# Moving the skip term of a state-space layer from diagonal matmuls to GpSimd, with a new order of the first stage

## The chip, the cores and the metric

The kernel runs on one core of one Trainium2 chip. A core has five engines with queues of their own: TensorE (PE, matmuls; the profile shows its weight loads apart as PEld), VectorE (DVE), ScalarE (ACT), GpSimd (POOL) and SyncE (SP, which here issues nearly all DMAs). Each engine runs its instructions in the order in which they are written, and waits at a semaphore where one is asked for. The metric is the device time of one execution in microseconds.

## The reference, cut to what matters

Two layers follow one another on 2048 tokens of width 512 (4 sequences of 512).

The first is a Mamba-2 layer with a residual. Its core, for 64 heads of 16 channels and chunks of 128 tokens:

```
z, xBC, dt = layernorm(x) @ W_in + b_in          # 1024 + 1280 + 64 columns
xBC        = silu(causal_conv(xBC, 4 taps))      # per channel
x, B, C    = xBC                                 # 1024, 128, 128 columns
dt         = clip(softplus(dt + dt_bias), 0.001, 0.1)
cum        = cumsum(-exp(A_log) * dt)            # in a chunk, per head
L[l, s]    = exp(cum[l] - cum[s]) for s <= l     # per head
y          = ((C B^T) * L) @ (x * dt)            # inside the chunk
           + exp(cum) * (C @ state)              # from the chunks before
           + D * x                               # the skip term
y          = y * silu(z);  y = y * rsqrt(mean(y*y)) * norm_w
x2         = x + y @ W_out + b_out
```

The second is a mixture of experts on layernorm(x2): 32 experts of inner width 256, 4 per token, chosen by a gate of `xn @ gate_w.T` (logits, a choice of two of four groups, then of four experts), at most 128 tokens per expert here, and a shared expert of width 512 that every token passes. The output is x2 plus both.

## The kernel before, in words

**First stage (`mamba_stage`, lines 226 to 1330).** The 2048 tokens are 16 chunks of 128; four chunks make a sequence. Channels lie on partitions for the projections: `project` multiplies tiles of W_in with the turned, normalized chunk (`xnT`). The x part (1024 channels) is eight tiles of 128, in three groups of 3, 3 and 2 tiles (`project_x`, `convolve_x`, `silu_x` with group 0, 1, 2). Heads are handled in four pieces of 16: for piece q the tile `L[:, q]` (128 x 2048) is filled from memory with the cumulative sums, turned into decays by ScalarE (`differences`, `decays`), multiplied by the masked C B^T (`masked`), and used by TensorE (`diagonal`). The name `masked(n, q)` stands on two engines: pieces 0, 1 and 2 on VectorE (L793), piece 3 on GpSimd (L515).

`diagonal(n, q)` (from L1176) writes two tiles of y, each in four strips of 32 partitions, which run side by side in the array. For each tile it first multiplies a diagonal matrix `dD` (the D values, made once by `head_gains`, L981) with x (L1194, four products), and then adds the eight products of L with the scaled x, `xd` (L1201). `add_diag` adds the result to the carried part of y, `gate_y` multiplies by silu(z), `project_out` (L1245) multiplies by W_out. The running state `S` is decayed on GpSimd (`decay_state`, L499), extended by `state` (L1235) and `add_state`, and read by `carry` (L1220) for the next chunk. The first chunk of a sequence has no carried part (`carried(n)` false), the last needs no state (`kept(n)` false).

The order is written by hand: every engine has a `step(s)` that calls its functions for several chunks at once, and the same step runs for s = -3 to 19. What one function waits for is written in it as `wait(semaphore, count)`. Eight PSUM banks are shared out by the constants in L59 to L61.

**Second stage (`moe_stage`).** For each chunk c TensorE turns the normalized rows (`turn_xn`, L1973), forms the logits (L1983), and runs the shared expert: `gate` and `up` (L2011), `down` (L2039). The logits of four chunks make a batch; ScalarE takes their tanh (L1643), and VectorE chooses experts and places for the batch (L1744 to L1826). GpSimd scatters the rows to the experts' places (L1607). Ten chunks' shared expert (`EARLY`) runs beside that, six after the experts. Experts follow (L2107, L2120, L2129), and GpSimd scatters their rows back (L1624). At the end `combine` (L1937) loads the four made rows of each token and sums them by weight with VectorE, one chunk after the other in `ORDER`, two chunks interleaved; for the last six chunks it also adds `down`'s result from PSUM (L1946), and `down` of a later chunk waits for that.

## Time and profile before

| what | value |
|---|---|
| median of three runs | 1038.92 us (1038.02 to 1042.76) |
| profiled execution | 1039.78 us |
| its span, first to last instruction | 1037.4 us |
| busy in the span: PE, PEld, DVE | 978.7, 812.7, 763.7 us |
| busy in the span: ACT, POOL | 567.0, 240.2 us |
| mean granted TensorE clock | 0.978 |

The profiled execution took 2.4 us more than its span, and 0.9 us more than the median. The first stage fills the span up to about 625 us, the choice of experts with the early shared expert the time to about 770 us, the experts that to about 963 us, and the weighted sum the rest. PE is busy for 94% of the span, but a share of the span says little where stages differ: in the first stage ask which engine has no gap, and in the others which wait ends last. Times of single instructions overlap a little in the timeline (an instruction is listed from its start to the landing of its last result), so the time that one takes in its queue is read as the distance from its start to the start of the next.

### The profile page before, as it was taken

To read this page: it belongs to the slowest core of one execution; us is meant where nothing else is said; L and a number is where in the kernel's file an instruction comes from. 1 tells how busy PE (TensorE), PEld (TensorE's weight loads), DVE (VectorE), ACT (ScalarE), POOL (GpSimd) and SP (SyncE) were. 2 spreads that over 40 slices of the span, in tenths; PEclk is the share of its full clock that TensorE was granted. 3 is DMA by queue.
4 is the path that set the end of the run, shared out by engine and by line. 5 is a ranking of instruction groups with operands and counts; after the bars stand their busy time and mean duration, and the time that the engine had idled before them with its cause. 6 is when DMAs were issued, how large, how long until landed. Compare 5 with 4: busy or idle time off the path is not lost. (4 is left out here: it accounts for less than half of the span.)

```text
span 1037.4 us, 23434 instructions
## 1 busy us (share of the span) xinstructions
PE 978.7 (94%) x9050; PEld 812.7 (78%) x9050; DVE 763.7 (74%) x1946; ACT 567.0 (55%) x1454; POOL 240.2 (23%) x214
## 2 busy tenths in 40 slices
PE   5988999999999999999999777899999999999996
PEld 4977878887888888788878547878878888888773
DVE  6899999999999999999999963886422222222488
ACT  1698697889779887978897921110002222222000
POOL 2022313212231222222122310476701111111000
PEclk9999999999999999999999988999999999999998
DMA  9752654464565356445634808735269999964686
GB/s 316 284 184 87 235 190 175 173 245 138 179 221 212 139 187 245 160 171 205 232 144 165 265 15 325 271 143 189 67 235 326 365 350 356 359 213 160 228 350 243
DMA packets 91705, 226.86 MB, mean 219 GB/s; under 512 B 12738, under 2 KB 29198, under 8 KB 81098
## 3 DMA queue, kind: packets, MB, share of 16 engines
q1 hardware_dynamic: 83056, 211.66, 56.6%
q0 software_dynamic: 7680, 13.31, 3.4%
q8 instruction: 71, 1.16, 0.4%
q10 hardware_dynamic: 858, 0.40, 0.1%
q14 instruction: 40, 0.33, 0.1%
HBM read 174.81 MB, written 62.65 MB: 229 GB/s over the span
## 5 line engine op out<-in xcount | busy, mean ns | idle before, releaser
L599 ACT ACTIVATE L<-L,cum_s 128x128 f32<-128x128 f32 x1024 | 310.6, 392 | 9.6 <-DMA L<-cum_rows 9.4
L1105 PE MATMUL bank<-xnT,win 128*128 128x131 f32 (+1 forms) x2304 | 274.6, 278 | 1.1 <-DVE cvx L765 1.1
L1105 PEld LDWEIGHTS bank<-xnT,win 128*128 128x128 f32 x2304 | 267.3, 193 | 6.3 <-issue 6.3
L609 ACT ACTIVATE L<-L 128x2048 f32<-128x2048 f32 x64 | 121.8, 1903 | 0.1
L1245 PE MATMUL bank<-wout,y 128*128 128x512 f32 x256 | 117.2, 601 | 1.9 <-DVE y L911 1.9
L759 DVE SCALAR_TENSOR_TENSOR cvx<-bank,hw,cvx 128x128 f32<-128x128 f32 x384 | 112.6, 345 | 5.1
L1918 DVE SCALAR_TENSOR_TENSOR tg<-tg,bank 128x256 f32<-128x256 f32 x32 | 13.5, 421 | 136.5 <-ACT tg L1693 136.5
L793 DVE TENSOR_TENSOR L<-L,cbm 128x2048 f32<-128x2048 f32 x48 | 110.2, 2297 | 2.8 <-ACT L L609 2.8
L515 POOL TENSOR_TENSOR L<-L,cbm 128x2048 f32<-128x2048 f32 x16 | 74.1, 4632 | 99.2 <-ACT L L609 99.2
L1245 PEld LDWEIGHTS bank<-wout,y 128*128 128x128 f32 x256 | 47.7, 192 | 54.8 <-issue 52.5
L1201 PE MATMUL bank<-L,xd 128*32 128x128 f32 x2048 | 81.2, 277 | 0.0
L2120 PEld LDWEIGHTS bank<-m_xnT,w1s 128*128 128x128 f32 x512 | 62.1, 192 | 15.8 <-issue 15.8
L1624 POOL DMA_INDIRECT made_rows<-win,dest x32 | 31.1, 972 | 180.8 <-ACT win L1688 175.7
L2039 PE MATMUL bank<-sd,hT 128*128 128x512 f32 x128 | 62.3, 632 | 9.6 <-DVE w3s L1946 6.9
L1649 ACT ACTIVATE tg<-bank 128x512 f32<-128x512 f32 x16 | 9.6, 597 | 107.9 <-PE bank L2011 107.9
L1693 ACT ACTIVATE tg<-bank 128x256 f32<-128x256 f32 x32 | 12.3, 385 | 100.2 <-PE bank L2120 100.2
L2120 PE MATMUL bank<-m_xnT,w1s 128*128 128x128 f32 x512 | 62.4, 275 | 0.8 <-ACT m_xnT L1681 0.8
L2120 PE MATMUL bank<-m_xnT,w3s 128*128 128x128 f32 x512 | 62.4, 275 | 0.0
L661 ACT ACTIVATE thx<-cvx 128x384 f32<-128x384 f32 (+1 forms) x48 | 23.2, 484 | 68.6 <-DVE cvx L849 63.8
L2129 PE MATMUL bank<-w2s,hT 128*128 128x512 f32 x128 | 60.2, 593 | 0.0
L1201 PEld LDWEIGHTS bank<-L,xd 128*32 128x32 f32 x2048 | 59.9, 112 | 0.3
L2120 PEld LDWEIGHTS bank<-m_xnT,w3s 128*128 128x128 f32 x512 | 59.7, 192 | 0.0
(251 smaller groups left out, 1564.9 us busy)
## 6 DMA issues: line engine op xcount, KB each, us to landing
L<-cum_rows SPq DMA_DIRECT2D x64, 1024.0 KB, 6.5
made_rows<-zeros SPq DMA_DIRECT2D x16, 1024.0 KB, 6.4
w1s<-in_L_ffn_w SPq DMA_DIRECT2D x32, 512.0 KB, 4.7
w3s<-in_L_ffn_w SPq DMA_DIRECT2D x32, 512.0 KB, 6.7
w2s<-in_L_ffn_w SPq DMA_DIRECT2D x32, 512.0 KB, 7.4
w1s<-made_rows SPq DMA_DIRECT2D x16, 1024.0 KB, 7.1
slot_rows<-zeros SPq DMA_DIRECT2D x16, 520.0 KB, 3.9
win<-slot_rows SPq DMA_DIRECT2D x32, 260.0 KB, 5.6
```

The costliest lines, as they stand in the source:

```text
L515: nc.gpsimd.tensor_tensor(piece, piece, cbm[:, n % 2:n % 2 + 1, :].to_broadcast([P, PH, P]), ALU.mult).then_inc(m_rd[q], 1)
L599: ins = nc.scalar.activation(row, row, ACT.Relu, scale=-1.0, bias=cum_s[:, n % 2, q * PH + h:q * PH + h + 1])
L609: nc.scalar.activation(L[:, q, :, :], L[:, q, :, :], ACT.Exp, scale=-1.0).then_inc(l_rd[q], 1)
L759: ins = nc.vector.scalar_tensor_tensor(out=out[:, t, :], in0=tap(t, j), scalar=w, in1=out[:, t, :], op0=ALU.mult, op1=ALU.add)
L793: nc.vector.tensor_tensor(piece, piece, cbm[:, n % 2:n % 2 + 1, :].to_broadcast([P, PH, P]), ALU.mult).then_inc(m_rd[q], 1)
L1105: ins = nc.tensor.matmul(into[:, t * wide:(t + 1) * wide], win[:, k, c0 + t * P:c0 + (t + 1) * P], xnT[:, n % 2, k, HALO - halo:HALO + P], ...
L1201: ins = nc.tensor.matmul(into[g * STRIP:(g + 1) * STRIP, :], xd_flat[:, n % 2, at:at + STRIP], L[:, q, h % PH, :], start=False, stop=(j == ...
L1245: ins = nc.tensor.matmul(bank[OUT][:, :], y[:, k, :], wout[:, k, :], start=(k == 0), stop=(k == KI - 1))
L1624: nc.gpsimd.indirect_dma_start(out=made_dram, out_offset=bass.IndirectOffsetOnAxis(ap=dest[:, e % 4:e % 4 + 1], axis=0), in_=ob(e), in_off ...
L2039: ins = nc.tensor.matmul(bank[down_bank(c)][:, :], hT[:, c % 2, f, :], sd[:, f, :], start=(f == 0), stop=(f == KS - 1))
L2120: ins = nc.tensor.matmul(bank[GUE[e % 2]][:, b + f * P:b + (f + 1) * P], w[:, e % NBUF, k, f * P:(f + 1) * P], xeT(e)[:, k, :], start=(k = ...
L2129: ins = nc.tensor.matmul(bank[DNE[e % 2]][:, :], hTe(e)[:, f, :], w2s[:, e % NBUF, f, :], start=(f == 0), stop=(f == KF - 1))
```

## The change

The skip term D*x is no longer accumulated by TensorE. GpSimd multiplies x by D for the whole chunk (`skip_gain`, 128 x 1024) into `dx`, which takes the place of `dD`, and, for chunks with a carried part, adds it to y in two halves (`add_skip`). `diagonal` loses its first four products per tile. `add_diag` now runs for every chunk: with no carried part it adds the PSUM bank to `dx`. GpSimd takes over the mask of piece 0 besides that of piece 3. The first of the four taps of the convolution of x group 2 (two tiles) goes from VectorE to ScalarE (`first_tap`). The steps of all five engines and the shares of the PSUM banks are written anew.

In the second stage the logits are formed as four partial products in four strips of 32 partitions (one for each quarter of the contraction), which ScalarE copies to SBUF (`take_parts`) and TensorE adds with a matrix of stacked identities (`add_parts`). The loads of the shared expert's up and down weights get a semaphore each, and down's is issued after one more batch of rows. `down_expert` of the last expert goes ahead of `up` of chunk 10. The late shared results are added to the base rows before the weighted sum (`add_late`), `down` waits for that instead of the finished sum, and the sum takes rows in other groups; `ORDER` swaps two chunks.

```diff
-XNT, DT, BC, CUM, CB, SQ, OUT = 6, 3, 2, 5, 4, 6, 7
-Z, X, XT = (1, 2), (7, 1, 6), (2, 0)
-OFF, ST, DIAG = (3, 2), (3, 4), (0, 5)
+XNT, DT, BC, CUM, CB, SQ, OUT = 5, 3, 3, 0, 4, 4, 7
+Z, X, XT = (5, 6), (6, 4, 2), (3, 1)
+OFF, ST, DIAG = (7, 1), (5, 5), (7, 0)
...
+            def skip_gain(n):
+                if here(n):
+                    for g in range(XG):
+                        wait(xs_rd[g], n + 1)
+                    wait(vset, 1)
+                    for h in range(2):
+                        wait(diag_ev[h], n)
+                    nc.gpsimd.tensor_tensor(dx[:, :, :], cvx[:, n % 2, :, :], over_heads(cols[:, D0:D0 + KI], P),
+                                            ALU.mult).then_inc(dx_rd, 1)
+            def add_skip(n, h):
+                if here(n) and carried(n):
+                    wait(off_ev[h], carries(n))
+                    wait(dx_rd, n + 1)
+                    half = slice(4 * h, 4 * h + 4)
+                    nc.gpsimd.tensor_tensor(y[:, half, :], y[:, half, :], dx[:, half, :], ALU.add).then_inc(yd_rd[h], 1)
...
             def step(s):
-                residual(s)
-                norm_root(s + 2)
...
+                residual(s - 1)
+                masked(s - 2, 0)
...
+            def first_tap(n):
+                if here(n):
+                    t0, t1 = GROUP[2], GROUP[3]
+                    wait(conv_set, 1)
+                    wait(x_ps[2], n + 1)
+                    wait(dx_rd, n - 1)
+                    wait(xT_ps[1], n - 1)
+                    for t in range(t0, t1):
+                        at = (t - t0) * (P + HALO)
+                        ins = nc.scalar.activation(cvx[:, n % 2, t, :], bank[X[2]][:, at:at + P], ACT.Identity,
+                                                   bias=hb[:, t:t + 1], scale=hw[:, t:t + 1])
+                    ins.then_inc(first_rd, 1)
...
             def add_diag(n, h):
-                if here(n) and carried(n):
-                    wait(off_ev[h], carries(n))
+                if here(n):
                     wait(diag_ps[2 * h + 1], n + 1)
-                    nc.vector.tensor_tensor(half_of(y, h), half_of(y, h), bank[DIAG[h]][:, :], ALU.add)\
-                        .then_inc(diag_ev[h], 1)
+                    if carried(n):
+                        wait(yd_rd[h], carries(n))
+                        skipped = half_of(y, h)
+                    else:
+                        wait(dx_rd, n + 1)
+                        wait(out_ps[h], n)
+                        wait(sq_rd[h], n)
+                        skipped = half_of(dx, h)
+                    nc.vector.tensor_tensor(half_of(y, h), skipped, bank[DIAG[h]][:, :], ALU.add).then_inc(diag_ev[h], 1)
...
             def diagonal(n, q):
...
-                        for g in range(STRIPS):
-                            nc.tensor.matmul(into[g * STRIP:(g + 1) * STRIP, :], dD[:, t, g * STRIP:(g + 1) * STRIP],
-                                             cvx[:, n % 2, t, :], start=True, stop=False)
...
-            sp.dma_start(su[:, :, :], shared_up.rearrange("(p k) f -> p k f", k=KH)).then_inc(sh_ld, 16)
-            sp.dma_start(sd[:, :, :], shared_down.rearrange("(k p) f -> p k f", p=P)).then_inc(sh_ld, 16)
+            sp.dma_start(su[:, :, :], shared_up.rearrange("(p k) f -> p k f", k=KH)).then_inc(su_ld, 16)
             load_batch(2)
+            sp.dma_start(sd[:, :, :], shared_down.rearrange("(k p) f -> p k f", p=P)).then_inc(sd_ld, 16)
...
+            def take_parts(b):
+                on.wait_ge(part_ps, b + 1)
+                on.wait_ge(lg_ps, b)
+                nc.scalar.activation(parts[:, :], bank[6][:, :], ACT.Copy).then_inc(part_rd, 1)
...
+            def add_late(c):
+                i = ORDER.index(c)
+                on.wait_ge(base_ld[i // 4], 16 * 4)
+                on.wait_ge(dn_ps, c + 1)
+                nc.vector.tensor_tensor(base_row(i), bank[down_bank(c)][:, :], base_row(i), ALU.add).then_inc(late_rd, 1)
...
             gated(10)
-            combine(0, 1)
+            combine(0)
+            combine(1)
             gated(11)
+            add_late(10)
             combine(2, 3)
+            combine(4)
...
             def logits(c):
...
-                    ins = nc.tensor.matmul(bank[6][:, j * EXPERTS:(j + 1) * EXPERTS], xnT(c)[:, k, :], gwT[:, k, :],
-                                           start=(k == 0), stop=(k == KH - 1))
+                    ins = nc.tensor.matmul(bank[6][k * EXPERTS:(k + 1) * EXPERTS, j * P:(j + 1) * P], gwT[:, k, :],
+                                           xnT(c)[:, k, :], start=True, stop=True)
...
+            def add_parts(b):
+                on.wait_ge(part_rd, b + 1)
+                wait_set()
+                for j in range(BATCH):
+                    ins = nc.tensor.matmul(bank[6][:, j * EXPERTS:(j + 1) * EXPERTS], parts[:, j * P:(j + 1) * P],
+                                           stack[:, :], start=True, stop=True)
+                ins.then_inc(lg_ps, 1)
...
             def down(c):
+                on.wait_ge(sd_ld, 16)
...
                 else:
-                    on.wait_ge(comb_rd, ORDER.index(c - 2) + 1)
+                    on.wait_ge(late_rd, c - 1 - EARLY)
...
             gate(EARLY)
+            down_expert(EXPERTS - 1)
             up(EARLY)
-            down_expert(EXPERTS - 1)
```

The new orders are best seen as the engines' queues. On TensorE, in the first stage at a chunk with a carried part, before: the last x projection, piece 0 of the diagonal products (tiles alternate between `dD` and `L`) and the cumulative sums.

```order
L1105 MATMUL bank7<-xnT,win 128x131 x12
L1194 MATMUL bank0<-cvx,dD 32x128 x4
L1201 MATMUL bank0<-L,xd 32x128 x8
L1194 MATMUL bank0<-cvx,dD 32x128 x4
L1201 MATMUL bank0<-L,xd 32x128 x8
L1152 MATMUL bank5<-tri,adt 64x128
L1155 MATMUL bank5<-adt,tri 128x64
```

The same place now, where two projections (x group 2, then B and C) stand ahead of piece 0:

```order
L1139 MATMUL bank2<-xnT,win 128x131 x8
L1139 MATMUL bank3<-xnT,win 128x131 x8
L1227 MATMUL bank7<-L,xd 32x128 x16
L1185 MATMUL bank0<-tri,adt 64x128
L1188 MATMUL bank0<-adt,tri 128x64
```

The two groups of `dD` products are gone, the sixteen products of a piece stand in a row, and the banks are others.

On GpSimd, one step of the first stage before (`rstd2` and `rstd` are roots of variances, `S` the state, `xb` the residual with its bias):

```order
L499 TENSOR_TENSOR S<-S,ecum 128x1024
L515 TENSOR_TENSOR L<-L,cbm 128x2048
L507 TENSOR_TENSOR rstd2<-vpe2,half_exp 128x1
L492 TENSOR_TENSOR xb<-x_in,bo 128x512
L479 TENSOR_TENSOR vpe<-mv,eps 128x1
L481 TENSOR_TENSOR rstd<-vpe,half_exp 128x1
```

One step now, with the second mask (the first `L` row), the two half additions to `y` and the product `dx`:

```order
L494 TENSOR_TENSOR xb<-x_in,bo 128x512
L536 TENSOR_TENSOR L<-L,cbm 128x2048
L501 TENSOR_TENSOR S<-S,ecum 128x1024
L522 TENSOR_TENSOR y<-y,dx 128x512 x2
L513 TENSOR_TENSOR dx<-cvx,cols 128x1024
L481 TENSOR_TENSOR vpe<-mv,eps 128x1
L483 TENSOR_TENSOR rstd<-vpe,half_exp 128x1
L528 TENSOR_TENSOR rstd2<-vpe2,half_exp 128x1
L536 TENSOR_TENSOR L<-L,cbm 128x2048
```

The queue has four rows more, two of them on `y`, for which VectorE waits.

On TensorE at the start of the second stage, before (`win` is the tile that holds rows, gate and shared-gate weights by then; `su` the shared up weights):

```order
L1973 MATMUL bank0<-ident,win 128x128 x4
L2011 MATMUL bank1<-first_xnT,win 128x128 x16
L1983 MATMUL bank6<-win,m_xnT 128x32 x4
L1973 MATMUL bank0<-ident,win 128x128 x4
L2011 MATMUL bank2<-first_xnT,su 128x128 x16
L1983 MATMUL bank6<-win,m_xnT 128x32 x4
L1973 MATMUL bank0<-ident,win 128x128 x4
L2011 MATMUL bank3<-first_xnT,win 128x128 x16
```

And now, down to the first product with `su`:

```order
L2027 MATMUL bank0<-ident,win 128x128 x4
L2074 MATMUL bank1<-first_xnT,win 128x128 x16
L2027 MATMUL bank0<-ident,win 128x128 x4
L2037 MATMUL bank6<-m_xnT,win 32x128 x4
L2074 MATMUL bank3<-first_xnT,win 128x128 x16
L2037 MATMUL bank6<-m_xnT,win 32x128 x4
L2027 MATMUL bank0<-ident,win 128x128 x4
L2047 MATMUL bank6<-stack,w2s 128x32 x4
L2074 MATMUL bank2<-first_xnT,su 128x128 x16
```

The second `gate` (into bank 3), the last logits of the first batch and their sum (`stack`) now stand ahead of the first `up`.

## Rows read from the trace of the kernel before

**Rows 1.** Windows: stretch, length, then busy us (instructions) by engine, clock, DMA share, GB/s.

```profile
200.00:300.00 100.00, 100.00 (x1129) 81.77 (x1128) 96.00 (x229) 89.31 (x243) 23.17 (x16) 1.00 0.52 185
300.00:400.00 100.00, 100.00 (x1069) 83.01 (x1068) 97.05 (x229) 87.28 (x236) 23.18 (x15) 1.00 0.49 181
600.00:640.00 40.00, 28.91 (x210) 22.53 (x211) 20.85 (x57) 5.37 (x8) 4.67 (x12) 0.78 0.38 137
```

**Rows 2.** Timeline of PE, one half of the diagonal products (start us, us, instruction).

```profile
317.48 0.43 PE L1194 MATMUL bank<-cvx,dD 128*32 128x128 f32 x8
317.73 0.62 PE L1201 MATMUL bank<-L,xd 128*32 128x128 f32 x16
318.16 0.40 PE L1194 MATMUL bank<-cvx,dD 128*32 128x128 f32 x8
318.38 0.62 PE L1201 MATMUL bank<-L,xd 128*32 128x128 f32 x16
```

**Rows 3.** Timeline of POOL: its mask, four chunks apart.

```profile
163.54 4.55 POOL L515 TENSOR_TENSOR L<-L,cbm 128x2048 f32<-128x2048 f32 x1 [5.04 <-ACT L L609]
307.19 4.55 POOL L515 TENSOR_TENSOR L<-L,cbm 128x2048 f32<-128x2048 f32 x1 [5.03 <-ACT L L609]
```

**Rows 4.** Timeline of DVE: a mask and the row after it, and first taps.

```profile
324.69 2.28 DVE L793 TENSOR_TENSOR L<-L,cbm 128x2048 f32<-128x2048 f32 x1
326.89 0.74 DVE L948 SCALAR_TENSOR_TENSOR x2o<-bank,rstd,xb 128x512 f32<-128x512 f32 x1
...
331.77 0.73 DVE L756 TENSOR_SCALAR cvx<-bank,hw,hb 128x128 f32<-128x128 f32 x2
```

**Rows 5.** Timeline of POOL: a 128x1024 product and a 128x512 sum.

```profile
300.22 1.93 POOL L499 TENSOR_TENSOR S<-S,ecum 128x1024 f32<-128x1024 f32 x1
...
327.78 1.28 POOL L492 TENSOR_TENSOR xb<-x_in,bo 128x512 f32<-128x512 f32 x1 [2.98 <-DVE x2o L948]
```

**Rows 6.** Timeline of DVE beside POOL's mask, and one row without.

```profile
308.75 2.67 DVE L759 SCALAR_TENSOR_TENSOR cvx<-bank,hw,cvx 128x128 f32<-128x128 f32 x9
...
570.92 0.68 DVE L831 SCALAR_TENSOR_TENSOR sz<-tz,sz 128x512 f32<-128x512 f32 x1
...
587.34 5.02 DVE L831 SCALAR_TENSOR_TENSOR sz<-tz,sz 128x512 f32<-128x512 f32 x1
```

**Rows 7.** Timeline of POOL at the same place as the last of these.

```profile
587.03 4.77 POOL L515 TENSOR_TENSOR L<-L,cbm 128x2048 f32<-128x2048 f32 x1 [5.77 <-ACT L L609]
```

**Rows 8.** Timeline of ACT: eight differences of 128x128.

```profile
307.02 2.43 ACT L599 ACTIVATE L<-L,cum_s 128x128 f32<-128x128 f32 x8
```

**Rows 9.** Timeline of PE: the second stage's start, and the first expert.

```profile
637.38 6.61 PE L2011 MATMUL bank<-first_xnT,su 128*128 128x128 f32 x32 [4.79 <-DMA sd<-in_L_ffn_shared_down]
643.83 0.98 PE L1983 MATMUL bank<-win,m_xnT 128*128 128x32 f32 x8
644.64 0.71 PE L1973 MATMUL bank<-ident,win 128*128 128x128 f32 x4
...
770.96 1.95 PE L2120 MATMUL bank<-m_xnT,w1s 128*128 128x128 f32 x16
```

**Rows 10.** Timeline of ACT: a 128x512 bank read, and tanh of the first logits.

```profile
631.27 0.60 ACT L1649 ACTIVATE tg<-bank 128x512 f32<-128x512 f32 x1 [4.60 <-PE bank L2011]
...
644.84 0.28 ACT L1643 ACTIVATE tl<-bank 128x128 f32<-128x128 f32 x1 [11.62 <-PE bank L1983]
```

**Rows 11.** Timeline of DVE: the first choice of experts begins.

```profile
645.15 0.23 DVE L1744 TENSOR_SCALAR score<-tl 128x128 f32<-128x128 f32 x1 [7.38 <-ACT tl L1643]
```

**Rows 12.** Timeline of PE: up of chunk 10, ahead of the last expert's down product.

```profile
957.93 3.74 PE L2011 MATMUL bank<-m_xnT,su 128*128 128x128 f32 x32
```

**Rows 13.** Timeline of DVE: the first weighted sums, and the last instruction.

```profile
975.07 5.39 DVE L1937 SCALAR_TENSOR_TENSOR w3s<-w1s,wk,w3s 128x512 f32<-128x512 f32 x8 [12.60 <-DMA w1s<-made_rows]
...
1034.28 0.69 DVE L1946 TENSOR_TENSOR w2s<-bank,w2s 128x512 f32<-128x512 f32 x1
```

**Rows 14.** Waits: PE's down product on the sum (us in total, times, longest).

```profile
PE bank L2039 <- DVE w3s L1946: 6.9, 2, 4.8
```

More of the change, by code:

```diff
@@ L745, in steplen, with convolve @@
                     nc.vector.tensor_tensor(adt[:, :], dts[:, n % 2, :], neg_a[:, :], ALU.mult).then_inc(adt_rd, 1)
-            def convolve(n, out, src, t0, tiles):
+            def convolve(n, out, src, t0, tiles, first=0):
                 def tap(t, j):
                     return src[:, t * (P + HALO) + j:t * (P + HALO) + j + P]
-                for j in range(TAPS):
+                for j in range(first, TAPS):
                     for t in range(tiles):
@@ L837, in convolve_x @@
                     wait(x_ps[g], n + 1)
[L838 to L839 removed]
+                    if g == 2:
+                        wait(first_rd, n + 1)
+                    wait(dx_rd, n - 1)
                     for h in range(t0 // 4, (t1 + 3) // 4):
                         wait(xT_ps[h], n - 1)
[L842 to L843 removed]
+                    convolve(n, cvx[:, n % 2, t0:t1, :], bank[X[g]][:, 0:(t1 - t0) * (P + HALO)], t0, t1 - t0,
+                             first=1 if g == 2 else 0).then_inc(xc_rd[g], 1)
             def silu_x(n, g):
@@ L1030, in step @@
-                add_diag(s - 2, 0)
-                take_z(s, 1)
+                convolve_bc(s)
+                add_state(s - 2, 1)
+                sum_squares(s - 2)
+                masked(s - 1, 2)
                 if s + 1 > 0:
                     normed(s + 1)
-                mask_cb(s - 1)
-                gate_y(s - 2, 0)
+                silu_bc(s)
+                mean_square(s - 2)
+                if s == CHUNKS + 1:
+                    early_gate()
+                    early_normed()
@@ new lines, in step @@
+                convolve_x(s, 1)
+                dt_in(s + 1)
+                carried_y(s - 1, 1)
+                carried_y(s - 1, 0)
+                convolve_x(s + 1, 0)
+                silu_x(s, 0)
+                decay_weights(s)
+                add_diag(s - 1, 1)
+                steplen(s + 1)
+                if s == CHUNKS:
+                    early_stats()
+                masked(s - 1, 1)
+                silu_z(s - 1, 0)
+                take_z(s, 0)
+                silu_x(s, 1)
@@ L1061, in _ @@
+                silu_z(s, 1)
+                if s + 2 > 0:
+                    stats(s + 2)
+                gate_y(s - 1, 1)
+                add_diag(s - 1, 0)
+                silu_x(s, 2)
+                gate_y(s - 1, 0)
+                take_bs(s)
+                mask_cb(s)
             nc.vector.memset(xd[:, 0, :, :], 0.0).then_inc(xd_zero, 1)
@@ L1294, in step @@
                 diagonal(s - 1, 1)
+                if s == CHUNKS:
+                    early_gate()
                 project_z(s + 1, 1)
-                project_x(s + 1, 1)
+                state(s - 1, 1)
+                project_out(s - 1, 0)
+                state(s - 1, 0)
+                turn_x(s, 1)
+                sum_columns(s - 1)
+                turn_x(s, 0)
+                project_out(s - 1, 1)
+                turn_xn(s + 2)
+                diagonal(s, 2)
             def early_turns():
@@ L2088, in _ @@
             logits(15)
+            down(4)
+            add_parts(3)
             up(5)
-            down(4)
             gate(6)
```

332 lines of the change are left out of this document (149 added, 183 removed).

## The prediction, written before the changed kernel ran

> **What bounds the kernel now.** I read the windows first, then the timeline of one chunk on each engine, then the waits and the chain of the second stage.
>
> The windows show two engines at their limit in the first stage: between 200 and 400 us TensorE has no free microsecond in either 100 us, VectorE is busy for 96.0 and 97.1, ScalarE for 89.3 and 87.3, GpSimd for 23.2 in each [rows 1]. GpSimd's mask, which stands once in each chunk, comes again four chunks later after 307.19 - 163.54 = 143.65 us, so a chunk takes 35.91 us on average [rows 3]. TensorE fills that, and VectorE, with the few hundredths between dependent instructions, very nearly does. Relieving one of them alone would bring little; this change relieves both. From 600 us the first stage drains: TensorE is busy for 28.9 of 40 us, at a mean granted clock of 0.78 [rows 1].
>
> The second stage begins with a stall: the first `up` product waits 4.79 us for the down weights, which it doesn't use, because both loads share a semaphore, and then takes 6.61 us [rows 9]. Behind it in the queue stand the last logits of the first batch; ScalarE's tanh has waited 11.62 us for them [rows 10], and VectorE begins to choose experts at 645.15 [rows 11]. From the first expert on (770.96) [rows 9] TensorE works without gaps until the last one. In the last part VectorE waits 12.60 us for the first made rows and starts to sum at 975.07; its last instruction starts at 1034.28 [rows 13], and TensorE's down products wait 6.9 us for sums [rows 14].
>
> **Part 1: TensorE in the first stage.** A `dD` group starts 0.25 and 0.22 us ahead of the `L` group behind it (317.48 to 317.73, 318.16 to 318.38) [rows 2]. A chunk has eight: 8 x 0.235 = 1.88 us, and 16 chunks 30.1 us. Its busy rows say more, since they overlap; the distance of starts is what the queue gives back. Nothing is added here, so a chunk's floor on TensorE becomes 35.91 - 1.88 = 34.03 us.
>
> **Part 2: does another engine become the bound?** VectorE loses a mask, 326.89 - 324.69 = 2.20 us, and two first taps, 0.73 us [rows 4], and gains an `add_diag` pair in the four chunks with no carried part: a 128x512 row is about 0.7 us [rows 6], so 8 x 0.7 / 16 = 0.35 us a chunk. From 35.91 at most that leaves 35.91 - 2.93 + 0.35 = 33.33 us, 0.7 under TensorE's floor. ScalarE was busy for (89.31 + 87.28) / 200 x 35.91 = 31.7 us a chunk and gains two 128x128 taps, 2 x 2.43 / 8 = 0.6 us [rows 8]: 32.3. GpSimd was busy for 8.3 us a chunk and gains a mask of 4.55 [rows 3], a 128x1024 product (1.93 by the nearest row, 2.3 at the mask's rate per element) and, in 12 of 16 chunks, two 128x512 sums of 1.28 each [rows 5], 1.9 on average: 16.9 us, half of the period. By sums TensorE stays the bound, with VectorE 2% behind it.
>
> **Part 3: does the order let it be reached?** GpSimd now stands between instructions of other engines: `add_diag` waits for its sums, `diagonal` for its second mask. I laid one chunk out in the new queues, adding up the distances of starts that the old rows have for the same instructions; positions below are such sums from the start of a step. In VectorE's queue, about 33.4 us long, the new sums on `y` have to fit between the two `carried_y` (ending at 18.6 and 19.2 us) and `add_diag` at 23.5: 2.56 us fit beside the three-tile convolution that lies there (2.67 us for its nine later taps, rows 6, and 1 us for the first). The mask of piece 3 falls beside scalings that read PSUM, that of piece 0 beside two convolutions, `skip_gain` beside the next chunk's first convolution. In TensorE's queue the tightest places are `state` (waits for `add_state` of the other half, since both halves now share a bank), `project_out` (after `gate_y`) and piece 1 of the diagonal (after VectorE's mask): each comes out 0.1 to 0.3 us after what it waits for. So the order can run at TensorE's floor, with nothing to spare; a hand-off late by 0.25 us in a chunk costs 4 us in 16. I take 26 of the 30.1 us. What is queued behind a late `state` is `project_out` and with it the whole next step.
>
> What GpSimd does beside VectorE is the uncertain price. The convolutions ran undisturbed beside GpSimd's mask (2.67 us for nine, rows 6, while the mask of 307.19 took its usual 4.55) [rows 3]. But the product of two SBUF tiles (`silu_z`) that came 0.3 us after a mask began took 5.02 us instead of 0.68 [rows 6], and ended 0.6 us after that mask [rows 7]: it was held, for 4.34 us. So a collision costs between 0 (a PSUM operand) and 4.34 us, and the new queues have more rows that can collide.
>
> [...]
>
> **Part 4: fill and drain.** The steps reach `project_out` half a step earlier than before, so less is left when the last projection ends; but in the last chunk the mask of piece 0 costs 4.55 instead of 2.28 us and the sums on y come in series (2 x 1.28), with no projection to hide them. I count -3 and +4 as bounds and take 0.
>
> **Part 5: the choice of experts.** `up` no longer stands, with its 4.79 us wait and 6.61 us, ahead of the last logits of batch 0. TensorE was free for it at 637.38 - 4.79 = 632.59. In its place come `gate` (3.7 us, as a full-speed group of 32 in rows 12), two shorter logits, a turn, ScalarE's copy of a bank (0.6) [rows 10] and the sum (0.8, as the old logits: 644.64 - 643.83) [rows 9]. Tanh then ends near 638.3 instead of 645.1: 6.8 us earlier. In batch 1 the sum stands behind a turn that needs rows VectorE makes just before it chooses, so 0.8 us is lost. The logits themselves fall from 0.81 to about 0.25 us (four strips side by side, as a `dD` group): for the five chunks whose logits come when TensorE is the bound 2.8 us less, minus two sums of 0.8. Together 6.8 - 0.8 + 1.2 = 7.2; I take 7. Bounds: 3 if the rows that VectorE waits for from memory pace it, 11.5 if the whole stall and the slow `up` vanish.
>
> **Part 6: the end.** The last expert's down product goes ahead of a 3.7 us group [rows 12], so the last scatter and the first load of made rows start 3.7 us earlier, and VectorE's first sum no longer waits for two rows. The waits of `down` on the sum (6.9 us) [rows 14] go, because the late rows are added first; of that about half was on the path. 3.7 + 3.3 = 7. Bounds: 3 if the 16 loads of 1 MB pace it, 10 if VectorE runs without a gap.
>
> **Sum.** 26 + 0 + 7 + 7 = 40 us. The profiled execution took 1039.8, so 999.8; it stands 0.9 us above the median of the runs, so I predict 999.
>
> **The rivals.**
> - *Hand-offs eat half of it.* Each chunk loses about 1 us more to late semaphores: stage one gives 10, the sum 24, the time 1015. For it: three places in TensorE's queue with 0.1 to 0.3 us of room. Against: before, two engines at 100 and 96% lived with as little.
> - *VectorE is held by short GpSimd rows.* Two holds of 1.28 us a chunk put VectorE at 33.33 + 2.56 = 35.9, the period of before. Only parts 5 and 6 remain: 1025. For it: the 5.02 us row; against: the new rows fall beside PSUM work in my layout.
> - *Slower: a mask is held or holds in every chunk.* One collision with a mask costs 4.34: 33.33 + 4.34 = 37.67, which is 1.76 over the old period, 28 us in 16 chunks, less the 14 of parts 5 and 6: 1053. It decides from 3.5 us of holds a chunk on (2.6 eat the gain, 0.9 more eat 14 us). For it: GpSimd has two masks now, and one late hand-off moves its whole queue. Against: its idle half lets it catch up in each chunk.
> - *The second stage gives nothing.* Loads pace both of its ends: 26 alone, 1013. For it: 12.60 us of waiting for made rows.
>
> **How the numbers follow.** Forecast 0.52 (its own range 985 to 1010); hand-offs 0.10; short holds 0.16; slower 0.08; second stage without gain 0.14. The range from 984 (30 + 3 + 11.5 + 10 less, never quite together) to 1026 takes in all but the slower case and parts of the tails. A difference under 0.5%, 5.2 us, can't be told from none here. Faster by more than that takes the first three and the last case, less a little for the upper tail: 0.87; within it 0.05; slower 0.08.
>
> **What would show it.** Right: between 150 and 450 us GpSimd's mask of piece 3 returns after 4 x 34.0 to 34.5 us; TensorE without gaps there; VectorE's products of two SBUF tiles at their old length; the first choice of experts 6 to 7 us earlier after the stage's start; the first sum 5 to 7 us earlier after the last expert, and no wait of `down` on a sum. Wrong: rows of 3 to 5 us on VectorE beside GpSimd's, TensorE waiting for `add_state` or a mask in each chunk, a period of 35 us or more.

## The result, and the profile after

The changed kernel takes 1005.57 us (median; 1004.94 to 1006.27), the kernel before 1040.16 in the same runs: a ratio of 0.965, 95% interval 0.960 to 0.970. The profiled span fell from 1037.4 to 1003.2 us, by 34.2, at the same mean clock (0.978). The forecast was 999, from a gain of 40. All times here and below are of executions in the faster of two states; one of before_both, of 1063.2 us, is left out.

Where the 34.2 us came from can be read off four instructions of each trace: the last `x2o` row of VectorE ends the first stage, the first product with `w1s` is the first expert, and the first product of the last such group the last expert. DVE and PE of before, then of after:

```profile
620.56 0.75 DVE L948 SCALAR_TENSOR_TENSOR x2o<-bank,rstd,xb 128x512 f32<-128x512 f32 x1 [1.56 <-PE bank L1245]
625.32 0.72 PE L1973 MATMUL bank<-ident,win 128*128 128x128 f32 x4 [1.60 <-PEq L1330]
949.07 1.95 PE L2120 MATMUL bank<-m_xnT,w1s 128*128 128x128 f32 x16
```

```profile
595.50 0.75 DVE L988 SCALAR_TENSOR_TENSOR x2o<-bank,rstd,xb 128x512 f32<-128x512 f32 x1 [1.36 <-PE bank L1272]
600.09 1.10 PE L2027 MATMUL bank<-ident,win 128*128 128x128 f32 x4 [2.57 <-PEq L1356]
920.16 1.95 PE L2188 MATMUL bank<-m_xnT,w1s 128*128 128x128 f32 x16
```

The rows at 625.32 and 600.09 are the second stage's first turn.

| stretch | before | after | gain | forecast |
|---|---|---|---|---|
| start to last `x2o` | 620.56 | 595.50 | 25.1 | 26 |
| from there to the first expert | 150.40 | 146.53 | 3.9 | 7 |
| first to last expert | 178.11 | 178.13 | 0 | 0 |
| last expert to the end of the span | 88.3 | 83.0 | 5.3 | 7 |

Windows of after: stretch, length, then busy us (instructions) of PE, PEld, DVE, ACT and POOL, clock, DMA share, GB/s.

```profile
200.00:300.00 100.00, 100.00 (x967) 82.23 (x966) 95.36 (x239) 92.59 (x248) 46.38 (x27) 1.00 0.66 208
300.00:400.00 100.00, 100.00 (x1000) 82.86 (x999) 96.64 (x239) 94.07 (x252) 47.78 (x26) 1.00 0.64 202
```

Beside [rows 1]: TensorE is still without a gap, VectorE as full as it was, ScalarE 5 points fuller, GpSimd at twice its work. A chunk takes less time now (34.16 us, below), so the same 96% of VectorE are 32.8 us a chunk instead of 34.7. The timeline of POOL in after (start us, us, instruction, idle before and its releaser):

```profile
163.15 4.56 POOL L536 TENSOR_TENSOR L<-L,cbm 128x2048 f32<-128x2048 f32 x1
...
300.42 4.56 POOL L536 TENSOR_TENSOR L<-L,cbm 128x2048 f32<-128x2048 f32 x1
...
306.17 4.54 POOL L536 TENSOR_TENSOR L<-L,cbm 128x2048 f32<-128x2048 f32 x1
311.78 2.52 POOL L522 TENSOR_TENSOR y<-y,dx 128x512 f32<-128x512 f32 x2 [1.07 <-DVE y L927]
325.84 2.14 POOL L513 TENSOR_TENSOR dx<-cvx,cols 128x1024 f32<-128x1024 f32 x1 [11.54 <-DVE cvx L890]
...
340.06 4.58 POOL L536 TENSOR_TENSOR L<-L,cbm 128x2048 f32<-128x2048 f32 x1
```

The row of 300.42 is the mask that [rows 3] showed: it comes back after 137.27 us in four chunks, 34.3 each, where it took 143.65. The `x2o` rows give the mean: from chunk 0 to chunk 12 they lie 409.9 us apart, against 431.0, so a chunk takes 34.16 and not 35.91 us. The second mask, the two sums and the product are the new work. Now the same kernel's VectorE and TensorE, at the places that the prediction spoke of:

```profile
306.99 2.67 DVE L799 SCALAR_TENSOR_TENSOR cvx<-bank,hw,cvx 128x128 f32<-128x128 f32 x9
309.70 1.03 DVE L805 TENSOR_TENSOR cvx<-cvx,lead 128x9 f32<-128x9 f32 x1
...
330.49 2.29 DVE L833 TENSOR_TENSOR L<-L,cbm 128x2048 f32<-128x2048 f32 x1
...
343.25 1.44 DVE L773 TENSOR_SCALAR dtm<-dtm 128x64 f32<-128x64 f32 x1
...
580.41 0.18 DVE L1030 BATCH_NORM_AGGREGATE m_mv<-stat 128x2 f32<-128x6 f32 x1
...
580.60 2.23 DVE L833 TENSOR_TENSOR L<-L,cbm 128x2048 f32<-128x2048 f32 x1
...
613.02 0.23 DVE L1782 TENSOR_SCALAR score<-tl 128x128 f32<-128x128 f32 x1 [0.99 <-ACT tl L1677]
...
940.19 6.14 DVE L1985 SCALAR_TENSOR_TENSOR w3s<-w1s,wk,w3s 128x512 f32<-128x512 f32 x8 [4.92 <-DMA w1s<-made_rows]
...
984.04 0.75 DVE L1985 SCALAR_TENSOR_TENSOR w2s<-w1s,wk,w2s 128x512 f32<-128x512 f32 x1 [2.92 <-DMA w1s<-made_rows]
```

```profile
582.88 1.93 PE L1227 MATMUL bank<-L,xd 128*32 128x128 f32 x32 [6.84 <-DVE L L833]
...
612.51 3.82 PE L2074 MATMUL bank<-first_xnT,su 128*128 128x128 f32 x32
...
623.95 5.37 PE L2103 MATMUL bank<-sd,hT 128*128 128x512 f32 x8 [1.76 <-DVE hT L1874]
...
742.03 1.95 PE L2188 MATMUL bank<-m_xnT,w1s 128*128 128x128 f32 x16
...
990.81 3.70 PE L2103 MATMUL bank<-sd,hT 128*128 128x512 f32 x8 [3.43 <-DVE hT L1874]
```

Four things are to be seen. VectorE's mask takes its old 2.29 us; between 200 and 500 us only two small rows are stretched, L805 and L773, and each ends when the GpSimd mask beside it ends (309.70 + 1.03 and 306.17 + 4.54; 343.25 + 1.44 and 340.06 + 4.58). In the drain TensorE waits 6.84 us for the last mask, which stands behind four statistics of the second stage in VectorE's queue. The choice of experts begins 613.02 - 600.09 = 12.9 us after the second stage's first turn, where it was 645.15 - 625.32 = 19.8 [rows 11], but the first expert comes only 3.7 us earlier, counted from that turn. And at the end TensorE, which waited for sums before [rows 14], waits for VectorE's `hT`.

### The profile page after: what moved, and what is told of

Read it like the earlier page. It is cut to its first block and busy times, and to the rows that moved or that the text cites. A ratio compares the mean times of both kernels' runs of the same rounds, so it can differ in the third digit from the quotient of the medians.

```text
span 1003.2 us, 21617 instructions
## 1 busy us (share of the span) xinstructions
PE 944.6 (94%) x8058; PEld 771.8 (77%) x8058; DVE 726.0 (72%) x1899; ACT 580.0 (58%) x1490; POOL 372.5 (37%) x270
## 5 line engine op out<-in xcount | busy, mean ns | idle before, releaser
L1139 PE MATMUL bank<-xnT,win 128*128 128x131 f32 (+1 forms) x2304 | 279.9, 279 | 0.0
L536 POOL TENSOR_TENSOR L<-L,cbm 128x2048 f32<-128x2048 f32 x32 | 145.8, 4558 | 3.9 <-ACT L L648 3.7
L1272 PE MATMUL bank<-wout,y 128*128 128x512 f32 x256 | 120.6, 616 | 7.4 <-DVE y L951 7.4
L513 POOL TENSOR_TENSOR dx<-cvx,cols 128x1024 f32<-128x1024 f32 x16 | 33.8, 2110 | 190.0 <-DVE cvx L890 190.0
L1227 PE MATMUL bank<-L,xd 128*32 128x128 f32 x2048 | 70.0, 278 | 12.0 <-DVE L L833 9.7
L833 DVE TENSOR_TENSOR L<-L,cbm 128x2048 f32<-128x2048 f32 x32 | 73.4, 2294 | 0.0
L1227 PEld LDWEIGHTS bank<-L,xd 128*32 128x32 f32 x2048 | 52.6, 110 | 21.7 <-DVE L L833 10.3
L2103 PE MATMUL bank<-sd,hT 128*128 128x512 f32 x128 | 59.7, 610 | 5.6 <-DVE hT L1874 5.2
```

Source lines behind the costliest of these rows:

```text
L536: nc.gpsimd.tensor_tensor(piece, piece, cbm[:, n % 2:n % 2 + 1, :].to_broadcast([P, PH, P]), ALU.mult).then_inc(m_rd[q], 1)
L833: nc.vector.tensor_tensor(piece, piece, cbm[:, n % 2:n % 2 + 1, :].to_broadcast([P, PH, P]), ALU.mult).then_inc(m_rd[q], 1)
L1139: ins = nc.tensor.matmul(into[:, t * wide:(t + 1) * wide], win[:, k, c0 + t * P:c0 + (t + 1) * P], xnT[:, n % 2, k, HALO - halo:HALO + P], ...
L1227: ins = nc.tensor.matmul(into[g * STRIP:(g + 1) * STRIP, :], xd_flat[:, n % 2, at:at + STRIP], L[:, q, h % PH, :], start=(j == 0), stop=(j ...
L1272: ins = nc.tensor.matmul(bank[OUT][:, :], y[:, k, :], wout[:, k, :], start=(k == 0), stop=(k == KI - 1))
L2103: ins = nc.tensor.matmul(bank[down_bank(c)][:, :], hT[:, c % 2, f, :], sd[:, f, :], start=(f == 0), stop=(f == KS - 1))
```

## The experiments

The theory to be tested: two engines bind the first stage, and the change works because it relieves both and finds GpSimd's new rows a place where they hold nobody; its rivals are that TensorE alone was the bound, that VectorE alone was, or that the order by itself made the gain. For every run the period is the mean from the `x2o` of chunk 4 to that of chunk 12, in the profiled execution. That is not the median one: it is the shortest of its kernel for before_dve, after_joint, after_downlast and after_oldsum, and the longest for first_new.

| kernel | median us (range) | ratio to before (95%) | period | first `x2o` | last `x2o` |
|---|---|---|---|---|---|
| before | 1040.2 | 1 | 35.91 | 110.3 | 620.6 |
| after | 1005.6 (1004.9 to 1006.3) | 0.965 (0.960 to 0.970) | 34.16 | 95.0 | 595.5 |
| before_pe | 1038.9 (1029.5 to 1041.6) | 0.995 (0.991 to 0.999) | 35.41 | 119.0 | 624.1 |
| before_dve | 1051.9 (1042.5 to 1056.0) | 1.010 (1.007 to 1.013) | 36.42 | 110.1 | 627.5 |
| before_both | 1055.5 (1044.0 to 1058.9) | 1.013 (1.009 to 1.017) | 36.50 | 116.5 | 637.8 |
| before_free | 1016.6 (1012.1 to 1023.0) | 0.978 (0.974 to 0.981) | 34.29 | 106.5 | 596.9 |
| after_mask_dve | 1018.8 (1014.6 to 1022.0) | 0.977 (0.970 to 0.984) | 35.08 | 95.0 | 608.1 |
| after_dt | 1006.8 (1005.0 to 1008.4) | 0.967 (0.965 to 0.969) | 34.27 | 94.3 | 596.4 |
| first_new | 1015.4 (1011.9 to 1018.0) | 0.975 (0.973 to 0.978) | 34.14 | 95.6 | 596.1 |
| after_joint | 1007.4 (1005.4 to 1010.0) | 0.969 (0.967 to 0.971) | | | 595.4 |
| after_downlast | 1011.3 (1009.9 to 1014.2) | 0.972 (0.970 to 0.974) | | | 595.6 |
| after_oldsum | 1009.3 (1006.0 to 1010.9) | 0.970 (0.968 to 0.973) | | | 595.7 |
| after_stats | 1003.6 (1000.9 to 1006.7) | 0.964 (0.961 to 0.966) | 34.15 | 94.8 | 592.3 |
| best | 1002.5 (1000.6 to 1004.6) | 0.963 (0.961 to 0.966) | 34.13 | 96.4 | 595.4 |

**One engine relieved, in the old order.** `before_pe` drops TensorE's diagonal products:

```diff
-                        for g in range(STRIPS):
-                            nc.tensor.matmul(into[...], dD[...], cvx[:, n % 2, t, :], start=True, stop=False)
...
-                                                       start=False, stop=(j == PAIR - 1))
+                                                       start=(j == 0), stop=(j == PAIR - 1))
```

> The kernel before without the diagonal products (the skip term D*x is left out of the result); nothing else is changed, VectorE keeps all its work. Theory (two engines bind the first stage, TensorE at 100% and VectorE at 96 to 97% of it): the 1.88 us a chunk can't be had, since VectorE's 34.7 us of a chunk and the hundredths between dependent instructions come next; the period falls to 34.9 to 35.5, and the time is 6 to 16 us shorter than before, 1024 to 1034. Rival (TensorE alone is the bound): the whole 1.88 a chunk, 28 to 30 us shorter, 1010 to 1012.

The period fell by 0.50 of the 1.88 us, and VectorE is what stops it, as `before_free` below bears out (windows of before_pe, columns as above):

```profile
60.00:80.00 20.00, 17.51 (x209) 15.38 (x212) 18.06 (x37) 20.00 (x54) 0.86 (x1) 0.84 0.62 240
80.00:100.00 20.00, 13.15 (x90) 12.60 (x83) 17.72 (x38) 10.61 (x31) 5.79 (x3) 0.76 0.28 95
...
200.00:300.00 100.00, 97.47 (x910) 78.97 (x909) 97.71 (x231) 88.19 (x240) 23.33 (x15) 1.00 0.52 186
```

TensorE has 2.5% of gaps now, VectorE is at 97.7%. The theory's period (34.9 to 35.5) is met, the rival's (34.0) is not. The time is not: the median fell by 1.3 us, and the ratio of 0.995 is 5 us. The 16 x 0.5 us were lost again in the fill, where the first `x2o` came 8.7 us later. Of these, 2.5 us stood already at the first cumulative sums, at a clock of 1.00 (24.21 us against 21.68 in before), 1.6 of them because TensorE's first load landed later. Another 4.3 are one row of VectorE, the one-time scaling of `wout`. DVE and POOL of before_pe, then of before:

```profile
87.12 7.51 DVE L987 TENSOR_SCALAR wout<-wout,cols 128x512 f32<-128x512 f32 x8
87.93 4.82 POOL L515 TENSOR_TENSOR L<-L,cbm 128x2048 f32<-128x2048 f32 x1 [6.88 <-ACT L L609]
```

```profile
83.44 3.25 DVE L987 TENSOR_SCALAR wout<-wout,cols 128x512 f32<-128x512 f32 x8
85.34 5.75 POOL L515 TENSOR_TENSOR L<-L,cbm 128x2048 f32<-128x2048 f32 x1 [6.40 <-ACT L L609]
```

One of the eight instructions took 4.74 us beside GpSimd's mask, the others 0.47 to 0.49; in before it was the mask that took longer. TensorE waited 6.85 us for the `y` behind that row, against 3.73. The rest, 1.9 us, comes with a lower clock: 0.84 and 0.76 from 60 to 100 us, where the kernel before had (windows of before)

```profile
60.00:80.00 20.00, 18.39 (x293) 16.36 (x292) 17.59 (x42) 19.62 (x51) 0.96 (x2) 1.00 0.78 270
80.00:100.00 20.00, 16.27 (x106) 13.72 (x105) 19.01 (x48) 16.61 (x46) 5.75 (x1) 0.91 0.20 65
```

The profiled execution took 1041.0 us; four of the ten took 1029.5 to 1030.7, and whether these were spared the held row is not shown.

`before_dve` gives the mask of piece 0 to GpSimd, and `before_both` does both:

```diff
                 rms_root(s - 1)
+                masked(s, 0)                      # GpSimd
...
                 scale_x(s - 1, 0)
-                masked(s - 1, 0)                  # VectorE
```

> The kernel before with the mask of piece 0 on GpSimd instead of VectorE, placed behind GpSimd's root of the output norm; TensorE's work is unchanged. Theory (TensorE is full): VectorE gets 2.2 us a chunk back and nothing comes of it, 1037 to 1042. Rival (VectorE is the one that paces, TensorE only looks full): up to 2.2 x 16 = 35 us shorter, 1005 to 1020.

> The kernel before with both of these: no diagonal products (the skip term is left out of the result) and the mask of piece 0 on GpSimd; the order of all else is the old one, and GpSimd has no skip work. Theory (what counts is that both engines are relieved): 20 to 28 us shorter, 1012 to 1020, about the 25.2 us that the first stage of the changed kernel gained. Rival (the new order is what makes it possible; the old one loses the gain to late hand-offs): less than half of that, 1028 to 1036.

Neither theory nor rival had this: both kernels are slower than before, by 10 and 13 us (by the ratios). I had expected `before_both` to show the gain. What happened stands in its VectorE queue (timeline), where `steplen` makes the step lengths out of rows of 128x64:

```profile
303.41 1.02 DVE L740 TENSOR_SCALAR poly<-edt 128x64 f32<-128x64 f32 x1
304.46 2.01 DVE L742 SCALAR_TENSOR_TENSOR poly<-poly,edt 128x64 f32<-128x64 f32 x4
```

and beside it on POOL:

```profile
299.83 4.55 POOL L515 TENSOR_TENSOR L<-L,cbm 128x2048 f32<-128x2048 f32 x1
304.33 1.28 POOL L492 TENSOR_TENSOR xb<-x_in,bo 128x512 f32<-128x512 f32 x1
```

The first small row ends at 304.43, with the mask (304.38); the next four last 2.01 us instead of 1.00, since the first of them stands beside the GpSimd row that ends at 305.61. Before, undisturbed, they were (DVE of before)

```profile
329.54 0.18 DVE L739 TENSOR_SCALAR poly<-edt 128x64 f32<-128x64 f32 x1
329.76 1.00 DVE L741 SCALAR_TENSOR_TENSOR poly<-poly,edt 128x64 f32<-128x64 f32 x4
```

From 200 to 500 us the two groups average 1103 and 477 ns in before_both, 267 and 225 in before: (1103 - 267) + 4 x (477 - 225) = 1.84 us a chunk. So VectorE gave away 2.2 us and got 1.84 back as holds, on rows ahead of `adt`, which TensorE needs for `cumulate`, and of `gate_y`. The scaling of `wout` was held here too, 7.50 us.

`before_free` asks whether the old order could have carried the relief if GpSimd had nothing to do with it: `diagonal` takes piece 0 straight from ScalarE, and the diagonal products are dropped as in `before_pe`.

```diff
-                    wait(m_rd[q], n + 1)
+                    wait(m_rd[q] if q else l_rd[q], n + 1)
...
-                masked(s - 1, 0)
```

> The kernel before with TensorE and VectorE relieved as in before_both, but with nothing given to GpSimd: the diagonal products and the mask of piece 0 are left out (the result lacks D*x, and a quarter of the heads lack the mask by C B^T). All queues keep the old order. Theory (before_both lost its gain to what GpSimd's mask does beside VectorE: 1.65 us of holds a chunk, on the small rows of steplen, and a later piece 0): 20 to 28 us shorter than before, 1012 to 1020, so the old order could have carried it. Rival (the old order's hand-offs are what loses it, whoever makes the mask): under 10 us shorter, 1030 to 1040.

The theory's 20 to 28 us came: 23.3, with a period of 34.29 (window of before_free):

```profile
200.00:300.00 100.00, 99.77 (x986) 81.80 (x985) 93.84 (x238) 89.65 (x239) 25.06 (x17) 1.00 0.56 203
```

TensorE is full again and VectorE is at 94%. So the old order can carry the relief of both; what it could not stand was GpSimd's second mask. From 120 to 560 us of before_both TensorE never waits for that mask, so its lateness is not the cause: all its waits, 17.1 us, are for VectorE's rows, 11.2 of them for `y`. Its clock was lower as well (windows of before_both):

```profile
200.00:300.00 100.00, 96.18 (x876) 77.65 (x875) 93.12 (x225) 83.07 (x221) 31.73 (x18) 0.97 0.53 187
```

The holds are shown; that they alone make the 2.2 us between 36.50 and 34.29 was not tried by moving `steplen`. Nor was VectorE relieved by itself without more work for GpSimd, nor the new order run with the diagonal products kept, nor `first_tap` tried alone.

**Relief taken back, in the new order.** `after_mask_dve` returns the second mask to VectorE.

```diff
-                masked(s - 2, 0)                  # GpSimd
...
+                masked(s - 1, 0)                  # VectorE
                 carried_y(s - 1, 1)
```

> The changed kernel with the mask of piece 0 back on VectorE, ahead of the carried parts of y; GpSimd keeps the mask of piece 3 and the skip work. Theory (VectorE is 95% busy in the changed kernel and becomes the bound at about 33.3 + 2.2 = 35.5 us a chunk plus its holds): 19 to 30 us slower than the changed kernel, 1025 to 1036. Rival (TensorE's floor alone sets the period, VectorE has slack): under 6 us slower, 1005 to 1012.

It lost 13 us, less than the theory's 19 to 30 and more than the rival's 6, with a period of 35.08: VectorE does become the bound (97.5%), but at 0.5 us less than I had summed. Window of after_mask_dve:

```profile
200.00:300.00 100.00, 97.98 (x986) 81.04 (x986) 97.53 (x236) 89.69 (x242) 36.45 (x24) 1.00 0.64 197
```

**Does the hold that is left cost anything?** `after_dt` moves the clamp of dt behind the carried parts.

```diff
-                dt_in(s + 1)
                 carried_y(s - 1, 1)
                 carried_y(s - 1, 0)
+                dt_in(s + 1)
```

> The changed kernel with one move in VectorE's queue: the clamp of dt (dt_in) behind the two carried parts of y instead of ahead of them, so that it no longer lies beside GpSimd's second mask, which held it for 1.24 us (1.44 instead of 0.20 us) in the chunks with a carried part. Theory A (TensorE's 34.03 us and its hand-offs set the period, VectorE has 2% of slack): within 3 us of the changed kernel, 1002 to 1007. Theory B (VectorE with its holds sets the period): up to 1.24 x 12 = 15 us shorter, 990 to 998.

The move missed its aim and still answered. The clamp now came beside GpSimd's sums, and was held longer (groups of one line, 163 to 534 us: busy us, mean ns). After, and after_dt:

```profile
L773 DVE TENSOR_SCALAR dtm<-dtm 128x64 f32<-128x64 f32 x11 | 7.6, 694 | 0.4
```

```profile
L773 DVE TENSOR_SCALAR dtm<-dtm 128x64 f32<-128x64 f32 x11 | 13.9, 1259 | 0.4
```

0.57 us more of holds in each chunk moved the period by 0.11 and the median by 1.3 us. So VectorE has slack for at least most of that: theory A. A version without any hold was not run.

**The second stage as a whole.** `first_new` joins the new first stage to the old second one.

> The first stage of the changed kernel with the second stage of the kernel before. Theory (the two stages' gains add up: 25.2 us of the span come from the first and 9.0 from the second): 1013.5 to 1016.5. Rival (the second stage gives little by itself; its gain is noise of the loads): 1006 to 1010.

1015.4: the gains add up, 24.6 us from the first stage (1039.9 to 1015.4) and 9.8 from the second.

**The way to the first expert.** `after_joint` loads the two weights one behind the other again, and lets `up` wait for both.

```diff
             sp.dma_start(su[:, :, :], ...).then_inc(su_ld, 16)
+            sp.dma_start(sd[:, :, :], ...).then_inc(sd_ld, 16)
             load_batch(2)
-            sp.dma_start(sd[:, :, :], ...).then_inc(sd_ld, 16)
...
                 on.wait_ge(su_ld, 16)
+                on.wait_ge(sd_ld, 16)
```

> The changed kernel with the shared expert's two weights loaded one behind the other as before, and `up` waiting for both; the rest of the second stage stays new. Theory (TensorE's queue paces the way to the first expert, and other waits of the changed kernel, 1.8 us for hT and 4.3 us for the choice, stand behind the stall and shrink by it): 1 to 4 us slower, 1006.5 to 1009.5. Rival (the stall and the slow products after it count in full, 4.79 + 2.9, as the forecast had it): 6 to 8 us slower, 1011.5 to 1013.5.

The median rose by 1.9 us, with ranges that overlap, and not here: the first expert came 145.0 us after the last `x2o` (after: 146.5), and `up` did not wait at all. Timeline of PE in after_joint:

```profile
611.65 1.02 PE L2047 MATMUL bank<-stack,w2s 128*128 128x32 f32 x8
612.51 3.82 PE L2074 MATMUL bank<-first_xnT,su 128*128 128x128 f32 x32
```

`up` starts 12.5 us after the stage's first turn, and before, the weights had landed after 637.38 - 625.32 = 12.1 us. So with `gate` of the next chunk ahead of `up` the stall is gone, whether or not the semaphores are apart. Semaphores apart in the old order were not tried.

**The end.** `after_downlast` puts the last expert's down product back behind `up`; `after_oldsum` restores the old sums in pairs, with the late shared result behind them.

```diff
-            down_expert(EXPERTS - 1)
             up(EARLY)
+            down_expert(EXPERTS - 1)
```

> The changed kernel with the last expert's down product behind the first of the late up products, where it was before. Theory (the end is paced by the first load of made rows, which waits for the last scatter): 3 to 4 us slower, 1008.5 to 1009.5. Rival (the later wait of 2.92 us for a load swallows it): 0 to 1 us, 1005.5 to 1006.5.

> The changed kernel with the old weighted sum: rows summed in pairs, the late shared result added behind the sum, `down` waiting for the finished sum, the old order of chunks; the last expert's down product stays early. The forecast's part 6 gave this 3.3 us: 1008 to 1010. Rival (the loads and VectorE's own rows set the length of the sum, whatever the order): within 1 us, 1004.5 to 1006.5.

The medians rose by 5.8 us, more than the theory's 3 to 4, and by 3.7, as forecast; the profiled executions by 4.9 and 1.0. First sums of after_downlast and of after_oldsum on DVE:

```profile
942.97 3.11 DVE L1985 SCALAR_TENSOR_TENSOR w3s<-w1s,wk,w3s 128x512 f32<-128x512 f32 x4 [10.24 <-DMA w1s<-made_rows]
```

```profile
942.80 5.39 DVE L1977 SCALAR_TENSOR_TENSOR w3s<-w1s,wk,w3s 128x512 f32<-128x512 f32 x8 [7.34 <-DMA w1s<-made_rows]
```

From the last expert's first product they start 23.6 and 22.5 us later, against 20.0 in after and 26.0 in before: 3.6 and 2.4 us of the 6.0 are explained, one by each part.

**The drain, and a faster version.** `after_stats` moves the four statistics ahead of `add_diag` of the last chunk, where VectorE waited 3.54 us for GpSimd's sums.

```diff
+                if s == CHUNKS:
+                    early_stats()
                 add_diag(s - 1, 1)
                 steplen(s + 1)
-                if s == CHUNKS:
-                    early_stats()
```

> The changed kernel with the statistics of the second stage's first four chunks (early_stats, 3.75 us) moved in VectorE's queue ahead of add_diag of the last chunk, into the 3.54 us that this waits for GpSimd's sums, instead of ahead of the last mask, for which TensorE waits 6.84 us. Theory (the last mask is what the end of the first stage waits for, and ScalarE had its data ready at 576.65, 3.95 us before the mask began): 3 to 4 us shorter than the changed kernel, 1001.5 to 1002.8. Rival (another wait, GpSimd's sums or the projection, ends last anyway): under 1 us, 1004.5 to 1006.

The first stage ended 3.2 us earlier (592.3): TensorE waits 2.69 instead of 6.84 us for the last mask. The first expert came 4.8 us earlier. The median fell by 2.0 only, with ranges that overlap; in the profiled run the end gave all of it back. PE and DVE of after_stats:

```profile
579.06 1.93 PE L1227 MATMUL bank<-L,xd 128*32 128x128 f32 x32 [2.69 <-DVE L L833]
...
988.02 6.34 PE L2103 MATMUL bank<-sd,hT 128*128 128x512 f32 x8 [4.40 <-DVE hT L1874]
```

```profile
994.40 0.69 DVE L1971 TENSOR_TENSOR w2s<-bank,w2s 128x512 f32<-128x512 f32 x1 [2.81 <-PE bank L2103]
```

The last down product waits for a gating that stands behind a pair of sums, then runs at a lower clock (6.34 us at a granted clock of 0.58, instead of 3.70 at 1.00), and VectorE waits for it. `best` adds to the move one in the sums:

```diff
-            combine(11, 12)
+            combine(11)
             gated(15)
             add_late(14)
-            combine(13)
+            combine(12, 13)
```

> The changed kernel with the statistics moved as in after_stats, and at the end the weighted sum of rows 11 alone, then the last gating (gated(15)), then rows 12 and 13 as a pair, so that the last down product has 6 us of VectorE's work beside it instead of 3.7. Theory (in after_stats the first stage's 3.3 us were given back at the end, where VectorE waited 2.81 us for that product): 4 to 6 us shorter than the changed kernel, 999.5 to 1001.5. Rival (the loads of made rows set the end): 1002.5 to 1005.

1002.5: the theory's 999.5 to 1001.5 is missed, and this is the lower edge of the rival's range. The last wait for that product is gone, but VectorE now waits 2.50 us for the one before it (DVE of best):

```profile
986.13 0.69 DVE L1971 TENSOR_TENSOR w2s<-bank,w2s 128x512 f32<-128x512 f32 x1 [2.50 <-PE bank L2103]
```

From the last expert's first product to VectorE's last result `best` takes 79.4 us, after 80.6, after_stats 85.2. In the drain, from the `x2o` of chunk 12 to the last, it takes 89.3 us, after 90.6, after_stats 87.7; its fill was 1.4 us longer than that of after. `best` is the fastest kernel of the study by its median, and its runs do not overlap with those of after, but the intervals of the two ratios do: that it is faster by 3 us is likely and not settled, nor is it that the second move adds to the first.

## Why the prediction was right, and where it was off

**Part 1 and 2, the two limits: right.** The forecast took 26 of 30.1 us and 25.1 came. Relieving TensorE alone gave 0.50 us a chunk, both without GpSimd's mask 1.62, and the change 1.75 of 1.88. `before_dve` lost 0.51, but it has GpSimd's mask in a bad place too, so it does not tell what relief of VectorE alone is worth.

**Part 3, the order: right in what it asked, too narrow in what it looked at.** The new queues run at TensorE's floor, and GpSimd's masks lie beside rows that read PSUM. I had weighed the collision of a mask with large products of two SBUF tiles, 4.34 us [rows 6, 7]. The holds that came are mostly of small rows, some of them with one SBUF tile for input, a case that I had given no price; in `before_both` they were 1.84 us a chunk, and nothing was left of the relief. The rival of short holds was thus real, in the old order; in the new one they fall into VectorE's slack.

**Part 4, fill and drain: taken as 0, measured 2.9 lost, and the 26 right by some luck.** Counted as the forecast counts, 16 periods give 16 x 1.75 = 28.0 us, 2 more than the 26, because hand-offs cost 2.1 us and not the 4.1 that I had allowed. 25.1 came, so fill and drain took 2.9 back, inside their bounds. The two misses nearly cancel. The first `x2o` comes 15.3 us earlier, but from chunk 12's on the drain takes 90.6 instead of 79.3 us. The forecast had no term for the four statistics ahead of the last mask: `after_stats` shows that their place alone costs 3.2.

**Part 5, the choice of experts: mis-sized, 7 against 3.9.** Its first half held: the choice began 6.9 us earlier, for a forecast of 6.8. The step that failed is the one from there to the first expert, which I let start as much earlier. TensorE's queue paces it: from 674.77 to 742.03 us of after TensorE is busy for 65.8 of 67.3. From the last `x2o` on it idles 10.7 us instead of 12.6, because waits for the choice (4.3 instead of 2.7), for `hT` (1.8 instead of 0.5) and ahead of the first turn (2.6 instead of 1.6) took the place of most of the 4.79 [rows 9], and the product behind one of them ran at a lower clock (5.37 instead of 3.70 us). The other 2.0 of the 3.9 us are less busy time.

**Part 6, the end: mis-sized, 7 against 5.3.** The first sum came 6.0 us earlier after the last expert, 3.6 by the early down product and 2.4 by the single first row, and 0.6 was given back behind it (60.6 us from the first sum to VectorE's last result, before 60.0). By the medians both edits are worth what was said or more (3.7 forecast, 5.8 measured; 3.3 forecast, 3.7 measured), together more than the whole 5.3, so they do not add up. How long the sums take varies: in the profiles of after, after_dt, after_stats, after_joint and after_mask_dve 60.0 to 65.2 us, in those of the six kernels with the old second stage 57.9 to 61.8. VectorE waits there for loads (2.92 us at 984.04) and, in after_joint and after_stats, 1.9 and 2.8 us for the last down product.

## What to carry to other kernels

Before work is moved to an engine with slack, list what runs beside its new place, the small rows too: held rows of 0.2 us gave VectorE back 1.84 of the 2.2 us that had been moved away, with TensorE waiting behind it. Two engines at their limit have to be relieved together, and one run with the work simply left out tells what the relief itself is worth, apart from where it went. A start that comes earlier is worth something only if the engine behind it was waiting for it: look at whether that engine has a gap.

## What the runs showed of the hardware

- A row of VectorE with a single SBUF tile for input can be held by GpSimd as well: `tensor_scalar` of 128x64 took 1.02 us beside a mask and 0.18 without, and ended with the mask to 0.05 us; one of 128x512 took 4.74 us beside a mask and 0.48 without (before_pe). The Trainium skill ("SBUF — State Buffer", section "Who interferes with whom") says that a VectorE instruction with at most one SBUF input does not contend with GpSimd outside the two-port modes, and that `tensor_scalar` can enter these. The held rows agree with that exception, though no view here shows the mode. Rows that read PSUM were not stretched (nine taps 2.67 us beside the mask of 306.17 in after).
- Which of the two gives way differs. In before the scaling of `wout` kept its 3.25 us and the mask beside it took 5.75 instead of 4.55; in before_pe the scaling took 7.51 and the mask 4.82. In both some of the scaling's instructions began behind the mask's start (85.34 and 87.93), so the trace does not show what decides.
- A product of TensorE takes longer behind a wait, but the wait alone does not tell how much. The last down product took 3.70, 5.40 (after_joint) and 6.34 us (after_stats) behind waits of 3.43, 3.76 and 4.40 us, with a granted clock of 1.00 in the first and 0.58 in the last; another down product took 5.37 us behind a wait of 1.76.
